# Layer 0 of a graph network on one core: scores of the last edge tiles, row maxima, exponentials and PSUM copies in another order and on other engines

**Profiler page.** One profiled execution on the slowest core, in us unless ns is written; L12 is line 12 of the kernel. 1 busy time (PEld: TensorE's weight loads), 2 busy tenths in 40 slices (PEclk: granted clock), 3 DMA queues, 4 the chain that ended last, 5 costly groups with the idle time before them and its releaser, 6 DMA issues.

```text
span 1915.8 us, 22924 instructions
## 1 busy us (share of the span) xinstructions
PE 1626.1 (85%) x7034; PEld 903.2 (47%) x7035; DVE 929.8 (49%) x2132; ACT 480.2 (25%) x1575; POOL 596.8 (31%) x644
## 2 busy tenths in 40 slices
PE   3888888888369899999999595759889899999588
PEld 1334444444265364645555473635444455555355
DVE  8877777777664534434343324976622211011412
ACT  0123333333334131323223111500110111111133
POOL 4404555565202435544551341627300000000000
PEclk9899999999668899999999697669989999999799
DMA  7140000100301321224231671656415221220020
GB/s 293 63 158 19 24 19 24 24 18 7 105 3 46 112 77 62 94 54 103 54 82 52 141 280 50 188 128 204 142 44 190 79 72 66 93 71 5 14 53 17
DMA packets 122344, 159.40 MB, mean 83 GB/s; under 512 B 51929, under 2 KB 64489, under 8 KB 121762
## 3 DMA queue, kind: packets, MB, share of 16 engines
q1 hardware_dynamic: 96336, 119.53, 19.9%
q0 software_dynamic: 22112, 30.02, 5.9%
q10 hardware_dynamic: 3826, 8.95, 1.3%
HBM read 142.52 MB, written 15.94 MB: 83 GB/s over the span
## 4 chain that ended last, share of the span: by engine, by line
PE 77%; DVE 13%; issue 4%; DMA 3%; ACT 2%; POOL 0%; SPq 0%; DVEq 0%; ACTq 0%; POOLq 0%
PE psum L379 76%; DVE arena L2339 2%; DVE ring L1117 2%; DVE stats L457 1%; DMA arena<-tab_w 1%; DMA arena<-in_edge_weight 1%; ACT xT L401 0%; ACT arena L995 0%; DMA tab_w<-xT,pair 0%; DVE xn L1786 0%; PE psum L950 0%; DVE xn L1805 0%; PE psum L2004 0%; DVE xn L1792 0%; DVE mv L458 0%
## 5 line engine op out<-in xcount | busy, mean ns | idle before, releaser
L379 PE MATMUL psum<-arena,ring 128*128 (+1 forms) x1504 | 337.0, 361 | 41.0 <-issue 39.4
L379 PE MATMUL psum<-arena 128*128 128x24 bf16 (+8 forms) x2124 | 333.5, 314 | 36.0 <-DVE arena L631 11.2
L379 PE MATMUL psum<-xT,ring 128*128 128x384 f32 x928 | 314.6, 500 | 9.9 <-ACT ring L2734 4.2
L379 PEld LDWEIGHTS psum<-arena 128*128 128x128 f32 (+4 forms) x2124 | 224.3, 155 | 181.2 <-issue 91.0
L379 PE MATMUL psum<-ring,arena 128*128 128x512 f32 (+1 forms) x592 | 276.9, 605 | 4.1 <-issue 3.3
L379 PE MATMUL psum<-ring,xT 128*128 128x512 f32 x552 | 253.4, 612 | 1.4 <-ACT xT L401 1.4
L379 PEld LDWEIGHTS psum<-xT,ring 128*128 128x128 f32 x928 | 180.5, 196 | 140.1 <-issue 25.5
L379 PEld LDWEIGHTS psum<-arena,ring 128*128 128x128 bf16 (+1 forms) x1504 | 137.1, 113 | 177.4 <-issue 96.8
L988 ACT ACTIVATE ring<-ring 128x128 f32<-128x128 f32 x416 | 123.3, 297 | 223.2 <-DVE ring L1203 223.2
L1203 DVE SCALAR_TENSOR_TENSOR ring<-psum,wa 128x1024 f32<-128x1024 f32 x104 | 127.3, 1224 | 91.7 <-PE psum L379 91.7
L601 POOL DMA_INDIRECT ranking<-tab_base,ranking x104 | 101.1, 973 | 209.6 <-PE psum L379 115.9
(11 more groups left out here) (432 smaller groups left out, 1656.1 us busy)
## 6 DMA issues: line engine op xcount, KB each, us to landing
ring<-in_L_ffn_w SPq DMA_DIRECT2D x22, 1024.0 KB, 7.4
ring<-in_L_gnn_m_w SPq DMA_DIRECT2D x8, 1024.0 KB, 6.1
ring<-in_L_ffn_expert_weights SPq DMA_DIRECT2D x8, 1024.0 KB, 5.5
ring<-tab_key SPq DMA_DIRECT2D x26, 256.0 KB, 3.2
ring<-in_L_gnn_Wv SPq DMA_DIRECT2D x5, 1024.0 KB, 5.2
tab_w<-xn SPq DMA_DIRECT2D x6, 768.0 KB, 14.7
arena<-tab_w SPq DMA_DIRECT2D x3, 1536.0 KB, 10.0
ring<-in_L_gnn_Ww SPq DMA_DIRECT2D x4, 1024.0 KB, 14.6
```

The costliest lines, as they stand in the source:

```text
L379: return nc.tensor.matmul(o, a, b, start=start, stop=stop)
```

**Starting point.**

| what | value |
|---|---|
| time, median of 3 runs | 1917.17 us (1916.83 to 1923.68) |
| the profiled execution's own time, its span | 1917.56 us, 1915.8 us |
| busy: PE, DVE, ACT, POOL | 1626.1 (85%), 929.8 (49%), 480.2 (25%), 596.8 us (31%) |
| granted TensorE clock, mean | 0.924 |
| chain that ended last, by engine | PE 77%, DVE 13%, issue 4%, DMA 3%, ACT 2% |
| chain, lines of layer 0 behind its loop | DMA arena<-tab_w 1%, ACT arena L995 below 0.5% |

**Task.**

```python
x = x + _L0_gnn_ref(_layernorm(x), edge_index, Wv, bv, Ww, bw, Wa, ba, gamma, beta)
# per edge and head (8 heads of 64): a score from a leaky ReLU of the linear form Ww of both end nodes,
#   weighted with Wa, plus ba
# per node and head: softmax of the scores over the node's edges, other pairs masked
# out = softmax @ (x @ Wv + bv), then ELU, + the input of the layer, layer norm, * gamma + beta
x = x + _L0_ffn_ref(_layernorm(x)[None], w_gating, gamma, w1, w2)[0]
```

**Change tried.**

- The scores of the last four tiles (100 to 103) are released one at a time, and GpSimd waits for each singly.
- The maxima of chunk 0 are handed over by themselves; ScalarE then makes the exponentials of chunk 0 of all 8 heads (into two idle weight slots of the ring), and waits for the third chunk before those of chunks 1 and 2.
- The addition of beta to x stands on VectorE between chunk 0 and chunk 1.
- The three copies of the transposed counts (cntT) go to ScalarE; so does, in each head, the third of the three copies of the transposed weights.
- VectorE joins the first ELU part in head 7, not in head 6, together with the second.
- The closing and opening matmuls with zeros take a bf16 view of the zeros.

```diff
@@ -587,9 +587,14 @@
         ost = view(NT * N * H8, NT, D)
-        pw = view(NT * N * H8 + NT * D, 2, NT, N)
+        pw = view(NT * N * H8 + NT * D, 2, NT - 1, N)
+        pw_flat = view(NT * N * H8 + NT * D, N * H8 // 2)
         pwT = [xT, xT2]
         wa99 = wa99_t[:]
+        pw0 = ring.slots[:, 6:8].rearrange("p s c n -> p (s c n)")[:, 0:H8 * N].rearrange("p (h n) -> p h n", h=H8)
+
+        def weights_of(h, t):
+            return pw0[:, h, :] if t == 0 else pw[:, h % 2, t - 1, :]
@@ -870,8 +875,9 @@
             assert banks.jobs["cnt0"][0] == CNT0
+            none = zeros[:].bitcast(BF16)
             for c in range(NT):
-                last = mm(cb[c], zeros[:, 0:P], zeros[:], True, False)
+                last = mm(cb[c], none[:, 0:P], none[:, 0:512], True, False)
             last.then_inc(eq_full, 2 * TB)
@@ -923,11 +929,11 @@
             for c in range(NT):
-                mm(cb[c], zeros[:, 0:P], zeros[:], False, True).then_inc(banks.full_of(f"cnt{c}"), 1)
+                mm(cb[c], none[:, 0:P], none[:, 0:512], False, True).then_inc(banks.full_of(f"cnt{c}"), 1)
             pe.wait_ge(z_free, ST + 2)
             pe.wait_ge(eq_free, ST + 1)
             for nm, b in (*zip(ZB, zb), ("small", small)):
-                mm(b[:, 0:N], zeros[:, 0:P], zeros[:, 0:N], True, True).then_inc(banks.full_of(nm), 1)
+                mm(b[:, 0:N], none[:, 0:P], none[:, 0:N], True, True).then_inc(banks.full_of(nm), 1)
@@ -947,7 +953,7 @@
                         for t in range(NT):
-                            last = nc.tensor.transpose(b[:, t * P:(t + 1) * P], pw[:, h % 2, t, c * P:(c + 1) * P], ident[:])
+                            last = nc.tensor.transpose(b[:, t * P:(t + 1) * P], weights_of(h, t)[:, c * P:(c + 1) * P], ident[:])
                         last.then_inc(banks.full_of(f"l0p{h}{c}"), 1)
@@ -987,17 +993,35 @@
                     last.then_inc(heads_summed, 1)
+            act.wait_ge(node_base, 1)
+            for c in range(NT):
+                act_copy(act, f"cntT{c}", cnt_dst[:, c, :], N)
+
+            def head_exp(h, t):
+                return nc.scalar.activation(weights_of(h, t), wm[:, t, :].rearrange("p (j h) -> p h j", h=H8)[:, h, :], ACT.Exp,
+                                            bias=gate[:, 5, t * H8 + h:t * H8 + h + 1],
+                                            accum_out=gate[:, 9, h * NT + t:h * NT + t + 1])
+
+            def head_transposed(h):
+                act_copy(act, f"l0p{h}{NT - 1}", pwT[h % 2][:, NT - 1, :], N)
+
             act.wait_ge(neg_max, 1)
             for h in range(H8):
-                    if h >= 2:
-                        banks.filled(act, f"l0p{h - 2}{NT - 1}")
-                    for t in range(NT):
-                        last = nc.scalar.activation(pw[:, h % 2, t, :], wm[:, t, :].rearrange("p (j h) -> p h j", h=H8)[:, h, :],
-                                                    ACT.Exp, bias=gate[:, 5, t * H8 + h:t * H8 + h + 1],
-                                                    accum_out=gate[:, 9, h * NT + t:h * NT + t + 1])
-                    last.then_inc(exp_done, 1)
-                    if h in (5, 7):
-                        elu_part_exp(act, (h - 5) // 2)
+                head_exp(h, 0)
+            act.wait_ge(neg_max, NT)
+            for h in range(H8):
+                if h >= 2:
+                    banks.filled(act, f"l0p{h - 2}{NT - 1}")
+                head_exp(h, 1)
+                head_exp(h, 2).then_inc(exp_done, 1)
+                if h >= 1:
+                    if h >= 3:
+                        banks.filled(act, f"l0y{h - 3}")
+                    head_transposed(h - 1)
+                if h in (5, 7):
+                    elu_part_exp(act, (h - 5) // 2)
+            banks.filled(act, f"l0y{H8 - 3}")
+            head_transposed(H8 - 1)
             elu_part_exp(act, 2)
@@ -1018,7 +1042,6 @@
         half_stats = sb("half_stats", [P, NT, 2, 6])
-        pw_flat = pw.rearrange("p b t n -> p (b t n)")
@@ -1035,7 +1058,9 @@
             for q in range(ST):
-                if q % TB == 0:
+                if q >= ST - TB:
+                    pool.wait_ge(w_ready, SB - 1 + q - (ST - TB) + 1)
+                elif q % TB == 0:
                     pool.wait_ge(w_ready, q // TB + 1)
@@ -1196,7 +1221,7 @@
-            def one_tile(i, b):
+            def one_tile(i, b, single=False):
                 T = UN * i + b
@@ -1205,7 +1230,11 @@
                                               op1=ALU.mult, accum_out=rank8[:, b:b + 1])
-                if b % TB == TB - 1:
+                if single:
+                    k = b % TB
+                    last = V.tensor_reduce(lin_sum[:, b // TB, k, :],
+                                           small[:, P + 24 * k:P + 24 * k + 24].rearrange("p (k h) -> p h k", k=3), AX, ALU.add)
+                elif b % TB == TB - 1:
                     last = V.tensor_reduce(lin_sum[:, b // TB], small[:, P:P + 24 * TB].rearrange("p (t k h) -> p t h k", t=TB, k=3),
@@ -1220,12 +1249,21 @@
+            def tile_score(T):
+                b = T % UN
+                dve.wait_ge(heads_summed, T + 3)
+                dve.wait_ge(halves_summed, T + 1)
+                dve.wait_ge(eq_free, T + 2)
+                V.tensor_tensor(w_edge0[:, T, :], w_sum[:, b, :], lin_sum[:, b // TB, b % TB, :], ALU.add).then_inc(w_ready, 1)
+
             def eight(i, first, last):
...
                     for k in range(TB):
-                        one_tile(i, TB * j + k)
+                        one_tile(i, TB * j + k, last and j == 1)
+                        if last and j == 1 and k >= 1:
+                            tile_score(UN * i + TB * j + k - 1)
                         if k == 0 and not (first and j == 0):
@@ -1234,7 +1272,8 @@
             eight(ST // UN - 1, False, True)
-            scores(SB - 1, 1)
+            tile_score(ST - 1)
+            V.tensor_copy(rank[:, ST - TB:ST], rank8[:, TB:2 * TB])
@@ -1280,22 +1319,19 @@
             V.tensor_copy(chunk2_i[:], chunk2_f[0:1, :])
-            for c in range(NT):
-                b = banks.filled(dve, f"cntT{c}")
-                V.tensor_copy(cnt_dst[:, c, :], b[:, 0:N]).then_inc(banks.free_of(f"cntT{c}"), 1)
-
             top, keep = gate[:, 4, 0:NT * H8], gate[:, 6, 0:NT * H8]
-            for t in range(NT):
-                V.tensor_tensor(x[:, t, :], x[:, t, :], BC["L0_gnn_beta"], ALU.add)
             for t in range(NT):
...
                 od.link(V.tensor_tensor(pw_flat[:, 0:quarter], pw_flat[:, 0:quarter], pw_flat[:, quarter:half], ALU.max))
-                od.link(V.tensor_reduce(top[:, t * H8:(t + 1) * H8], pw_flat[:, 0:quarter].rearrange("p (j h) -> p h j", h=H8), AX,
-                                        ALU.max))
-            nc.vector.tensor_scalar(keep, top, 0.5 * MASKED, None, ALU.is_gt)
-            nc.vector.tensor_scalar(gate[:, 5, 0:NT * H8], top, -1.0, None, ALU.mult).then_inc(neg_max, 1)
+                top_t = top[:, t * H8:(t + 1) * H8]
+                od.link(V.tensor_reduce(top_t, pw_flat[:, 0:quarter].rearrange("p (j h) -> p h j", h=H8), AX, ALU.max))
+                V.tensor_scalar(gate[:, 5, t * H8:(t + 1) * H8], top_t, -1.0, None, ALU.mult).then_inc(neg_max, 1)
+                if t == 0:
+                    for c in range(NT):
+                        V.tensor_tensor(x[:, c, :], x[:, c, :], BC["L0_gnn_beta"], ALU.add)
+            V.tensor_scalar(keep, top, 0.5 * MASKED, None, ALU.is_gt)
             def head_out(h):
@@ -1323,15 +1359,16 @@
                 od.link(nc.vector.tensor_tensor(s3, s3, keep.rearrange("p (t h) -> p h t", h=H8)[:, h, :], ALU.mult))
-                for c in range(NT):
+                for c in range(NT - 1):
                     b = banks.filled(dve, f"l0p{h}{c}")
...
                     elu_low(h // 2 - 2)
-                if h >= 6:
-                    elu_join(h - 6)
+                if h == 7:
+                    elu_join(0)
+                    elu_join(1)
             head_out(H8 - 1)
```

**Outcome.** Change in run time: -0.38%.

The changed kernel took 1910.64 us (median of 6 runs, 1909.38 to 1913.03); the kernel before, run beside it, took 1919.62 us (6 runs, 1916.83 to 1923.68). The two medians differ by 9.0 us. The ratio on record is 0.9962, with a 95% interval of 0.9949 to 0.9975: 0.4% faster, or some 7 us. The profiled execution has a span of 1907.6 us against 1915.8 before, 8.2 us less.

What follows compares the result with a forecast made beforehand. From the last edge tiles to the heads' end, a chain of scatters, table load, maxima and heads was taken to bind, no engine short. Waits 4.6 us, clock 3 to 4, less about 2: 5.5 saved, 1911.5 us (1906.5 to 1915.5, 8 in 10).

Steps and rivals of the forecast that it cites:

- Waits in the heads: Heads: head 0 and head 1's transposes sooner (1.8 us), shorter wait before head 6 (1.0), none before head 7 (1.8): 4.6 us.
- The clock in the heads: TensorE in the heads: if the clock holds once the waits shrink, 3 to 4 us more saved.
- The join's cost: Last head: the ELU join of 4.1 us on VectorE, now ahead of its output, takes back about 2 us.
- Single scores: Last four scatters: scoring their tiles singly saves 0.5 us, no more, because GpSimd is still busy with the four before.
- The maxima: VectorE around the table load: beta eats its idle time and the 0.5 us; the last maxima stay at about 515.9.
- The bf16 zeros: Matmuls with zeros: they end ahead of the table load and save nothing.

**Why the prediction was right, and where it missed.**

I had forecast 1911.5 us; 1910.64 us was measured. That the time came this close is in part luck. I had taken 5.5 us off 1917.17 us, the median of the 3 runs that I had; the median of 6 was 1919.62 us, and the saving 9.0 us by the medians, some 7 us by the ratio and 8.2 us in the traces. It came out by errors in both directions: 11.5 us gained in the heads, where my terms (4.6, plus 3 to 4, less 2) add up to 5.6 to 6.6, a little more than the 5.5 that I wrote; and 1.2 us lost ahead of them, where I had put nothing.

**The main cause.** The exponentials of chunk 0, made while VectorE still takes maxima, let TensorE start its second group of transposes without a wait and shorten the waits later on; in the traces TensorE then runs at 2.4 GHz where it ran at 1.2 GHz. With that part alone undone the kernel took 1922.3 us, 1.0005 of the kernel before (0.9993 to 1.0018), against 0.9962 (0.9949 to 0.9975) with it. From the first exponential after all maxima to the scaling of the last head the two traces show 42.82 us before and 31.34 after: 11.48 us. Of these 4.5 are waits: 0.96 because head 0 needs two exponentials and not three, 0.74 between the first two groups of transposes, 0.96 ahead of head 6 (2.37 to 1.41), 1.79 ahead of head 7's values. The clock gave 9.36: the busy time of TensorE from the first transposes to those of head 3 fell from 12.31 to 8.28 us, and from head 6's transposes to the end from 13.45 to 8.12. The late ELU join took 2.33 back. That the early exponentials are needed is shown by the times; the split into waits and clock is read from one trace of each kernel.

**Waits in the heads, forecast at 4.6 us: right.** 4.5 us, term by term. ScalarE took 2.3 us per head and not the 1.95 that I had put, because its copy of the transposed weights comes on top; that stayed below TensorE's 2.95.

**The clock in the heads, forecast at 3 to 4 us: mis-sized, 9.36 measured.** The forecast gave a price only to the half clock behind the wait of head 6, and there 5.33 us came back. For the first heads, where the mean clock was 0.55, it had no term: I had taken for granted that they are slow in any order. They gave the other 4.03 us. Before, TensorE ran at half clock for 11.7 us from its first transpose on (two times one minus the granted clock, summed over short windows), with one wait of 0.74 us in between. In the changed kernel, which has no such wait, it was 2.8 us. In the three profiled kernels with the wait (before; all of the heads' change undone; only the early exponentials undone) it took 11.7, 6.7 and 10.5 us, in the five without it 2.8 to 3.9 us, so it is not the luck of one trace alone. The Trainium skill, "TensorE: Matmul & The Clock Gate", section "What's actually happening", has the number of slow matmuls at a start differ between runs of one kernel. That would make part of the 11.48 us luck, and the traces agree so far as the heads with all of their change undone took 38.51 us, against 42.82 in the profile before. The ratios of the times, 0.9962 against 1.0002 and 1.0005, put the whole gain of the heads at some 8 us (0.4% of 1920).

**The join's cost of about 2 us: right** (2.33). Put back to head 6 it brings back a wait of 2.51 us and values at half clock: 2.8 us more in the trace. The time, 1912.83 us with a ratio of 0.9965, can't be told from the changed kernel's 0.9962.

**Single scores, forecast to save 0.5 us: wrong.** They cost 1.9 us: 14.22 us from the last scaling to the table load, against 12.31. I had read the late start at 485.65 as a late score; it was the price of a second wait ahead of the scatter. In the changed kernel the score of tile 100 lay ready for 7 us, and its scatter still stood 2.82 us behind the one ahead of it. Before, a scatter with two waits stood 2.84 us after the one ahead of it, with one wait 2.35 us; now all of the last four have two. With one wait for all four scores the last three were 2.40 to 2.47 us apart and 1.56 us came back; the other 0.35 us are not accounted for. The Trainium skill, "Perfetto Trace Analysis", section "Identifying Dependency Chains", says that further waits of an instruction may be put into event-semaphore instructions ahead of it. That would fit, as each of these scatters also waits for the landing of the one ahead of it, but no trace here shows such an instruction.

**The maxima, forecast to end where they did (515.9): missed.** 517.2, although the loop ended 3.15 us sooner. Besides the waits, the table load to the start of chunk 2 took 19.06 us, not 16.55. GpSimd's store of tab_base and its load of 208 KB of bucketed records had moved closer to it (issued 0.3 us before and 2.0 us after it, before the change 1.6 and 4.4 us after). With the two held back until the table was in, the load had landed 14.77 us after its issue, VectorE did not wait for chunk 2, and the exponentials of head 0 began 22.07 us after the issue instead of 23.61.

**The bf16 zeros, forecast to save nothing: wrong.** I had looked only at the closing matmuls, and for those no run speaks against it; they were not run alone. The opening ones stood on the path of the loop's first tile: 5.46 us of fp32 matmuls, for which VectorE waited 3.90 us. The first gathers came 2.85 us sooner; with the opening ones alone in fp32 again they came 2.0 us later and the kernel took 1914.76 us. The three parts around the loop, +3.15, -1.91 and -2.42 us, nearly cancel: with the heads as before and these parts kept the kernel took 1920.73 us, 1.0002 of the kernel before (0.9984 to 1.002).

**What stays open.** The full clock came 3 to 9 us later in the three traces with a wait of 0.74 us among the first transposes than in the five without. That is not explained, nor is it shown that the wait is what does it: the three are also the three without early exponentials, and no kernel had the one without the other. The closing zeros, the count copies on ScalarE, and the third copy of a head on ScalarE were not run alone, nor were the early exponentials without that copy. In the kernels with early DMAs the table load took 19.05 to 21.36 us to chunk 2, in two groups; what decides between them wasn't found, and the larger wait of the kernel with one wait may be of that kind.

**What to carry to other kernels.**

Where a short stage begins on a cold TensorE, look first for what fills its smallest waits: work that another engine can do ahead of the last dependency can buy more than the waits that it fills, as here, where the clock gave back twice as much as they did. When a queue paces a chain of small DMAs, count the waits ahead of each one before releasing them one by one, and before moving a DMA earlier look at which transfer on the critical path it will then overlap. When an operation occurs at both ends of a loop, find both places in the timeline before calling it free.

**What the runs showed of the hardware.**

- After 26 to 34 us of idle time TensorE ran at 1.2 GHz and came to 2.4 GHz after 2.8 to 3.9 us of unbroken work in five kernels, but after 6.7, 10.5 and 11.7 us in the three in which one wait of about 0.75 us fell among the first transposes. In the changed kernel the clock rose at 522.0, when TensorE had done nothing but transposes since 519.25.
- A wait of 1.4 us ahead of head 6 left the clock at 1.00 in the changed kernel. One of 2.37 us was followed by 0.69 before and by values of 3.94 us with the exponentials back in the heads, but by values of 2.12 us at 545.51 with all of the heads' change undone. Ahead of head 7's values, waits of 1.79, 2.51 and 3.13 us were each followed by 4.07 us for 18 matmuls that take 2.12 at full clock.
- A second semaphore wait on GpSimd ahead of an indirect scatter cost 0.4 to 0.5 us (2.82 to 2.89 us between scatters against 2.35 to 2.47), and 0.7 us ahead of the last one (3.11 against 2.40).
- Three loads of 1.5 MB had landed within 14.77 us of their issue when no other DMA ran beside them. With one of 52 KB and one of 208 KB from GpSimd's queue, issued 0.3 us ahead of them and 2.0 us after, the third was in use only after 19.05 to 21.36 us (six kernels); issued 1.6 and 4.4 us after them, it was 16.55 us (one kernel).
